# A graph attention and mixture-of-experts layer: the low half of each pair of tiles divided between VectorE and GpSimd

## The chip, the core and the metric

The kernel runs on one core of a Trainium2 chip. Five engines work side by side, each with its own queue of instructions, and wait for one another through semaphores: TensorE (PE, matrix products), VectorE (DVE), ScalarE (ACT), GpSimd (POOL) and SyncE (SP, which issues transfers). The metric is device time of one execution in microseconds (us), lower is better.

## The reference

The input is a table x of 3327 rows with 128 features and a 3327 x 3327 adjacency of zeros and ones. The graph part, which the change touches, computes

```
h    = layernorm(x)
Q, K = rows of h @ Wq.T, h @ Wk.T, each divided by its length
att  = softmax over j of (K Q^T)[i, j] where adj[i, j] > 0
prop = att @ h        (rows without a neighbour keep h)
x    = x + 0.5 * prop + 0.5 * h
```

Behind it stand a causal attention with four heads, a router and eight experts, of which each row takes two; then the sum is returned. None of that is changed.

## The kernel before, in words

The rows are padded to 26 tiles of 128, handled as 13 blocks of 256. The graph stage goes over 13 x 13 = 169 pairs: m = 13 * i + j, block i of the queries of the result against block j of the neighbours. A pair is held as 128 x 512 numbers. "A row" below means the 13 pairs with one i.

Exact products in half precision need each number as a high half (rounded to f16) and a low half (the remainder, f16 again). For each pair the engines do this, in this order:

- PE, `g_scores(m)` (L1024): six products of Q and K halves into PSUM bank m % 4.
- ACT, `g_exps(m)` (L493): exp from PSUM into Eg, two buffers in turn.
- DVE, `mask(i, p)` (L692): Em = (adjacency > 0) * Eg, both read from SBUF, into one of three buffers. It waits for the exp and until the low half of pair m - 3 has read its buffer.
- ACT, `g_highs(m)` (L498): Gh = f16 copy of Em, four buffers.
- DVE, `low_half(m)` (L699): Gl = Em - Gh, four buffers, signalled by g_low.
- PE, `g_propagate(m)` (L1037, L1039): eight products of Gh and Gl with the features, summed over a row in PSUM.

Each engine's order is fixed by the loops. PE does the scores of pair m + 3 and then the propagation of pair m. ACT does the exp of pair m and then the copy of pair m - 1. DVE does the mask of pair m and then the low half of m - 1.

Once a row is summed up, its result is finished while the next row runs. DVE does five small instructions at p = 4 and 5 (`shares_1`, `shares_2`, L713 to L720); ACT scales the sums behind its copy at p = 7 (`result_scaled`, L513); POOL adds up with four instructions of 128 x 256 f32 (`blend`, L386, L391 twice, L393); DVE takes moments at p = 12 (L725). POOL has nothing else to do in the stage. The adjacency of a row is loaded by SP into one of two slots, as soon as the masks of the row before last are done.

In the profile all small buffers of the stage have the name of the memory they lie in: Eg and Em are `tmp`, Gh, Gl and the blend's buffers are `U`, the adjacency is `adj_bytes`, the features' halves are `Qs`, the halves of Q and K are `half_bytes`, X1 is `X`.

Of the kernel before, what the change touches and what calls it, by code (L numbers as in the profile page):

```python
# [10 lines left out]
ALU = mybir.AluOpType  # L11
# [7 lines left out]
NB = NT // 2  # L19
# [10 lines left out]
HW16 = 2 * C + 1  # L30
GRING = 4
GLAG = 3
NP = NB * NB
LN_EPS = 1e-5
RMS_EPS = 1e-6
# [22 lines left out]
def wait(eng, sem, value):  # L58

    if isinstance(value, int) and value <= 0:  # L60
        return
    eng.wait_ge(sem, value)
# [19 lines left out]
def graph_ffn_program(nc, x, adj, w_small, w1, w3, w2, rope, tables, tables16, out):  # L82
    ctx = ExitStack()
    with ctx:
# [3 lines left out]
        def sem(name):  # L88
            return ctx.enter_context(nc.semaphore(name))
# [29 lines left out]
        def cut(n, rows=P):  # L119
# [30 lines left out]
        Em = [tmp[:, 2048 + 512 * k:2560 + 512 * k] for k in range(3)]  # L150
# [4 lines left out]
        Gh = [g_halves[:, 1024 * k:1024 * k + 512] for k in range(GRING)]  # L155
        Gl = [g_halves[:, 1024 * k + 512:1024 * k + 1024] for k in range(GRING)]
# [37 lines left out]
        norm_ready, turned, turned_read, h_kept = map(sem, ("norm_ready", "turned", "turned_read", "h_kept"))  # L194
        qk_done, qk_squared, sums_done, roots_done, qn_done, qn_turned, qkh_done, qkl_done = map(sem, (
            "qk_done", "qk_squared", "sums_done", "roots_done", "qn_done", "qn_turned", "qkh_done", "qkl_done"))
        g_scored, g_exp, g_masked, g_high_act, g_low, g_prop, x1_done = map(sem, (
            "g_scored", "g_exp", "g_masked", "g_high_act", "g_low", "g_prop", "x1_done"))
        h_high = sem("h_high")
        shares_ready, g_read, blend_step = sem("shares_ready"), sem("g_read"), sem("blend_step")  # L200
        stats_done, u_done = sem("stats_done"), sem("u_done")
# [45 lines left out]
        def last_filled(n):  # L247

            return [b for b, _, last in row_fills(n) if last] if n >= 0 else []
# [104 lines left out]
        def _(pool):  # L354
# [29 lines left out]
            def blend(i):  # L384
                pool.wait_ge(shares_ready, i + 1)
                pool.tensor_tensor(g_own, H1[:, 2 * i:2 * i + 2, :],  # L386
                                   gs[:, 4:6].unsqueeze(2).to_broadcast([P, 2, C]), ALU.mult).then_inc(blend_step, 1)
                pool.wait_ge(g_read, 2 * (i + 1))
                for half in range(2):
                    pool.wait_ge(blend_step, 3 * i + 1 + half)  # L390
                    pool.tensor_tensor(g_own, g_own, g_scaled[:, :, half, :], ALU.add).then_inc(blend_step, 1)  # L391
                pool.wait_ge(blend_step, 3 * i + 3)
                pool.tensor_tensor(X1[:, 2 * i:2 * i + 2, :], X1[:, 2 * i:2 * i + 2, :], g_own,  # L393
                                   ALU.add).then_inc(x1_done, 2)
            for i in range(NB):
                blend(i)

            def rope_add(i):
                pool.wait_ge(rope_parts, i + 1)
# [59 lines left out]
        def _(act):  # L459
# [30 lines left out]
            def g_exps(m):  # L490
                act.wait_ge(g_scored, m + 1)
                wait(act, g_masked, m - 1)
                act.activation(Eg[m % 2], ps[:, m % GRING, :], ACT.Exp, scale=1.0 / (UNIT * UNIT)).then_inc(g_exp, 1)  # L493

            def g_highs(m):
                act.wait_ge(g_masked, m + 1)
                wait(act, g_prop, m + 1 - GRING)
                act.activation(Gh[m % GRING], Em[m % 3], ACT.Copy).then_inc(g_high_act, 1)  # L498
# [9 lines left out]
            def result_scaled(i):  # L508
                act.wait_ge(shares_ready, i + 1)
                wait(act, x1_done, 2 * i)  # L510
                for t in range(2):
                    halves = ps[:, 4 + i % 2 * 2 + t, 0:2 * (C + 1)].rearrange("p (a c) -> p a c", a=2)[:, :, 0:C]
                    act.activation(g_scaled[:, t, :, :], halves, ACT.Copy,  # L513
                                   scale=gs[:, 2 + t:3 + t]).then_inc(g_read, 1)

            for m in range(NP):
                g_exps(m)
                if m > 0:
                    g_highs(m - 1)
                if m > NB and m % NB == 7:  # L520
                    result_scaled(m // NB - 1)
            g_highs(NP - 1)
            result_scaled(NB - 1)
# [90 lines left out]
        def _(dve):  # L614
# [73 lines left out]
            def mask(i, p):  # L688
                m = i * NB + p
                dve.wait_ge(g_exp, m + 1)  # L690
                wait(dve, g_low, m - 2)
                dve.scalar_tensor_tensor(out=Em[m % 3],  # L692
                                         in0=adj2[:, i % 2, 2 * p:2 * p + 2, :].rearrange("p t c -> p (t c)"),
                                         scalar=0.0, in1=Eg[m % 2], op0=ALU.is_gt, op1=ALU.mult).then_inc(g_masked, 1)

            def low_half(m):
                dve.wait_ge(g_high_act, m + 1)
                wait(dve, g_prop, m + 1 - GRING)
                dve.tensor_tensor(Gl[m % GRING], Em[m % 3], Gh[m % GRING], ALU.subtract).then_inc(g_low, 1)  # L699


            has, inv, keep = gs[:, 0:2], gs[:, 2:4], gs[:, 4:6]
# [7 lines left out]
            def shares_1(i):  # L710
                dve.wait_ge(g_prop, NB * (i + 1))
                wait(dve, x1_done, 2 * i)
                link(dve.tensor_scalar(has, sums_of(i), 0.0, None, ALU.is_gt))  # L713
                link(dve.scalar_tensor_tensor(out=inv, in0=sums_of(i), scalar=1.0, in1=has, op0=ALU.add,
                                              op1=ALU.subtract))
# [6 lines left out]
            def x1_moments(i):  # L722
                dve.wait_ge(x1_done, (i + 1) * 2)
                for t in range(2):
                    dve.bn_stats(st6[:, bass.ds(i * 2 + t, 1), :].rearrange("p a c -> p (a c)"),  # L725
                                 tile_of(X1, i, t)).then_inc(stats_done, 1)

            for i in range(NB):
                for k in range(2):
                    dve.wait_ge(adj_in[k], 16 * (i + 1))  # L730
                for p in range(NB):
                    mask(i, p)
                    if i > 0 or p > 0:
                        low_half(i * NB + p - 1)
                    if i > 0:
                        if p == 4:
                            shares_1(i - 1)
                        if p == 5:
                            shares_2(i - 1)
                        if p == 12:  # L740
                            x1_moments(i - 1)
            low_half(NP - 1)
            shares_1(NB - 1)
            shares_2(NB - 1)
# [241 lines left out]
        def _(pe):  # L986
# [30 lines left out]
            def g_scores(m):  # L1017
                i, j = m // NB, m % NB
                wait(pe, g_exp, m + 1 - GRING)
                parts = ((QKh, QKh), (QKh, QKl), (QKl, QKh))  # L1020
                for w in range(2):
                    jt = 2 * j + w
                    for k, (qa, ka) in enumerate(parts):
                        ins = pe.matmul(ps[:, m % GRING, w * BT:(w + 1) * BT], qa[:, 0, jt * P:(jt + 1) * P],  # L1024
                                        ka[:, 1, i * BT:(i + 1) * BT], start=(k == 0), stop=(k == len(parts) - 1))
                ins.then_inc(g_scored, 1)

            def g_propagate(m):
                i, j = m // NB, m % NB
                if j == 0:  # L1030
                    wait(pe, g_read, (i - 1) * 2)
                pe.wait_ge(g_low, m + 1)
                for w in range(2):
                    for t in range(2):
                        at = w * BT + t * P
                        bank = ps[:, 4 + i % 2 * 2 + t, :]
                        pe.matmul(bank[:, 0:HW16], Gh[m % GRING][:, at:at + P], H16[:, 2 * j + w, :],  # L1037
                                  start=(j == 0 and w == 0), stop=False, skip_group_check=True)
                        ins = pe.matmul(bank[:, 0:C + 1], Gl[m % GRING][:, at:at + P], H16[:, 2 * j + w, 0:C + 1],  # L1039
                                        start=False, stop=(j == NB - 1 and w == 1), skip_group_check=True)  # L1040
                ins.then_inc(g_prop, 1)

            pe.wait_ge(qkl_done, NB)
            pe.wait_ge(h_high, 2 * NB)
            for m in range(GLAG):
                g_scores(m)
            for m in range(NP):
                if m + GLAG < NP:
                    g_scores(m + GLAG)
                g_propagate(m)  # L1050
# [269 lines left out]
```

## Time and profile before

| what | value |
|---|---|
| median of 3 runs | 1196.05 us (1195.84 to 1198.48) |
| the profiled execution | 1197.34 us, its span 1194.6 us |
| PE busy | 1043.4 us (87%) |
| DVE busy | 801.6 us (67%) |
| ACT busy | 624.1 us (52%) |
| POOL busy | 385.0 us (32%) |
| graph stage, first scores to last blend | 90.7 to 345.7 us of the span |

The shares of busy time are means over stages that differ. The graph stage takes about a fifth of the span; what a change there is worth is read from its own windows. A line of the timeline gives the start, the duration, the engine and the line of the kernel, then output and input with their sizes; "x2" stands for two instructions in one line, and a bracket at its end for idle time and who ended it.

### The profile page before, as it was taken

How to read it: one execution, taken by the hardware profiler on the slowest of the kernel's cores; microseconds unless marked ns; L12 is line 12 of the kernel's file. 1: busy time of each engine (PE TensorE's matmuls, PEld its weight loads, DVE VectorE, ACT ScalarE, POOL GpSimd, SP SyncE). 2: the span in 40 equal slices, each digit the busy share in tenths (PEclk: the TensorE clock that was granted, in tenths of full speed). 3: DMA queues.
4: the chain of work that ended last, by engine and by line, in shares of the span. 5: the costliest groups of instructions: out<-in, count | busy, mean ns of one | idle time of the engine just before them, and what ended most of it. 6: DMA issues, size and time to landing. Idle time of an engine off the chain costs nothing.

```text
span 1194.6 us, 24210 instructions
## 1 busy us (share of the span) xinstructions
PE 1043.4 (87%) x8658; PEld 714.0 (60%) x8658; DVE 801.6 (67%) x1525; ACT 624.1 (52%) x906; POOL 385.0 (32%) x337
## 2 busy tenths in 40 slices
PE   3539999999957488999999999999479999999998
PEld 2428788787846233344333343323259999999997
DVE  5558999999969474677777767835554444444444
ACT  1328787877843223444444444565235555555554
POOL 3340221212126503122101100432325555555554
PEclk9769999999989788899999999999679999999999
DMA  8002354444501330000000000010000000000000
GB/s 336 0 0 116 124 222 154 192 185 161 225 5 40 73 123 1 1 1 1 1 1 1 1 1 1 1 53 1 0 1 0 0 1 0 1 0 0 1 31 26
DMA packets 11781, 62.10 MB, mean 52 GB/s; under 512 B 1216, under 2 KB 6208, under 8 KB 7872
## 3 DMA queue, kind: packets, MB, share of 16 engines
q1 hardware_dynamic: 11712, 61.19, 13.7%
q8 instruction: 42, 0.69, 0.2%
q14 instruction: 27, 0.22, 0.1%
HBM read 55.65 MB, written 1.70 MB: 48 GB/s over the span
## 4 chain that ended last, share of the span: by engine, by line
PE 68%; DVE 13%; issue 10%; POOL 4%; ACT 3%; DMA 0%; DVEq 0%; POOLq 0%; ACTq 0%; SPq 0%
PE ps L1223 17%; PE ps L1140 13%; PE ps L1234 8%; PE ps L1119 7%; PE ps L1087 6%; PE ps L1024 5%; PE ps L1037 4%; DVE U L699 3%; DVE cm L785 3%; PE ps L1002 2%; PE ps L1039 2%; POOL tmp L401 1%; PE ps L1151 1%; POOL half_bytes L405 1%; PE ps L1011 1%
## 5 line engine op out<-in xcount | busy, mean ns | idle before, releaser
L557 ACT ACTIVATE tmp<-ps 128x1024 f32<-128x1024 f32 (+1 forms) x182 | 180.6, 993 | 224.9 <-PE ps L1119 178.0
L785 DVE TENSOR_REDUCE cm<-ps 128x2 f32<-128x512 f32 (+1 forms) x364 | 225.0, 668 | 105.0 <-PE ps L1087 104.1
L1223 PE MATMUL ps<-adj_bytes 128*128 (+1 forms) x1872 | 224.9, 276 | 12.7 <-DVE tmp L920 6.9
L450 POOL TENSOR_TENSOR H<-tmp,H 128x768 f16<-128x768 f32 x104 | 171.0, 1645 | 152.6 <-ACT H L598 152.6
L920 DVE TENSOR_TENSOR tmp<-ps,tmp 128x768 f32<-128x768 f32 x104 | 99.6, 958 | 157.6 <-ACT tmp L593 157.6
L1223 PEld LDWEIGHTS ps<-adj_bytes 128*128 128x128 f16 x1872 | 180.7, 99 | 33.6 <-issue 7.1
L1140 PE MATMUL ps<-tmp,V 128*64 128x512 f32 (+1 forms) x728 | 195.2, 615 | 2.2 <-ACT tmp L557 1.9
L598 ACT ACTIVATE H<-tmp 128x768 f16<-128x768 f32 x104 | 87.7, 843 | 124.6 <-DVE tmp L920 124.6
L1037 PE MATMUL ps<-Qs,U 128*128 128x257 f16 x676 | 131.5, 275 | 18.3 <-DVE U L699 18.0
L1024 PE MATMUL ps<-half_bytes 128*128 128x256 f16 x1014 | 139.3, 275 | 1.4 <-DVE half_bytes L683 1.4
L699 DVE TENSOR_TENSOR U<-tmp,U 128x512 f16<-128x512 f32 x169 | 133.2, 788 | 0.0
L417 POOL TENSOR_TENSOR H<-H,zr 128x512 f32<-128x512 f32 x26 | 26.5, 1039 | 329.8 <-DVE zr L812 329.8
L692 DVE SCALAR_TENSOR_TENSOR tmp<-adj_bytes,tmp 128x512 f32<-128x512 int32 x169 | 122.3, 724 | 4.1 <-ACT tmp L493 2.8
L1234 PE MATMUL ps<-adj_bytes,H 128*128 128x128 f16 x1872 | 122.2, 220 | 2.8 <-POOL H L450 2.8
L1039 PE MATMUL ps<-Qs,U 128*128 128x129 f16 x676 | 122.3, 221 | 0.0
L493 ACT ACTIVATE tmp<-ps 128x512 f32<-128x512 f32 x169 | 100.7, 596 | 32.6 <-PE ps L1024 32.6
L1234 PEld LDWEIGHTS ps<-adj_bytes,H 128*128 128x128 f16 x1872 | 113.6, 98 | 5.8 <-POOL H L450 3.4
L1087 PE MATMUL ps<-Ks,Qs 128*128 128x256 f16 (+1 forms) x728 | 110.8, 277 | 5.1 <-DVE cm L785 5.1
L498 ACT ACTIVATE U<-tmp 128x512 f16<-128x512 f32 x169 | 105.6, 625 | 17.0 <-DVE tmp L692 16.3
L1119 PE MATMUL ps<-Qs,Ks 128*128 128x512 f16 (+1 forms) x364 | 112.9, 382 | 1.3 <-DVEq L807 1.3
L1119 PEld LDWEIGHTS ps<-Qs,Ks 128*128 128x128 f16 x364 | 22.9, 98 | 147.8 <-ACT tmp L557 89.2
L593 ACT ACTIVATE tmp<-ps 128x768 f32<-128x768 f32 x104 | 84.2, 810 | 31.7 <-PE ps L1223 25.5
(121 smaller groups left out, 1138.2 us busy)
## 6 DMA issues: line engine op xcount, KB each, us to landing
adj_bytes<-in_adj SPq DMA_DIRECT2D x26, 1664.0 KB, 10.1
half_bytes<-in_w SPq DMA_DIRECT2D x3, 1536.0 KB, 7.1
adj_bytes<-in_rope SPq DMA_DIRECT2D x1, 3328.0 KB, 10.6
Qs<-half_bytes SPq DMA_DIRECT2D x12, 144.0 KB, 2.9
X<-in_x SPq DMA_DIRECT2D x2, 448.0 KB, 4.7
out<-U SPq DMA_DIRECT2D x1, 896.0 KB, 3.6
Ks<-half_bytes SPq DMA_DIRECT2D x6, 144.0 KB, 2.6
X<-in_x SPq DMA_DIRECT2D x2, 384.0 KB, 4.6
```

The lines of the kernel that those rows point to most:

```text
L450: pool.tensor_tensor(hhl[u], hh_[u], hhh[u], ALU.subtract).then_inc(gated_low, 1)
L557: act.activation(dst, pair, ACT.Exp, scale=SCALE).then_inc(e_ready, 1)
L699: dve.tensor_tensor(Gl[m % GRING], Em[m % 3], Gh[m % GRING], ALU.subtract).then_inc(g_low, 1)
L785: dve.tensor_reduce(cm[:, t, 2 * g:2 * g + 2, j:j + 1].rearrange("p h j -> p (h j)"), row_bank(a_seen)[:, 0:2 * keys].rearrange("p (h k) - ...
L1024: ins = pe.matmul(ps[:, m % GRING, w * BT:(w + 1) * BT], qa[:, 0, jt * P:(jt + 1) * P], ka[:, 1, i * BT:(i + 1) * BT], start=(k == 0), sto ...
L1037: pe.matmul(bank[:, 0:HW16], Gh[m % GRING][:, at:at + P], H16[:, 2 * j + w, :], start=(j == 0 and w == 0), stop=False, skip_group_check=True)
L1039: ins = pe.matmul(bank[:, 0:C + 1], Gl[m % GRING][:, at:at + P], H16[:, 2 * j + w, 0:C + 1], start=False, stop=(j == NB - 1 and w == 1), s ...
L1087: ins = pe.matmul(bank[:, h * keys:(h + 1) * keys], Qs[:, b, 2 * g + h, t * P:(t + 1) * P], Ks[:, g, j * BT:j * BT + keys], start=not diag ...
L1119: ins = pe.matmul(out_, Ks[:, g, j * BT + u * P:j * BT + (u + 1) * P], Qs[:, i, 2 * g:2 * g + 2, q0:BT], start=True, stop=k >= 2)
L1140: ins = pe.matmul(dst, V[:, 2 * j + u, g, :], src, start=k == 0, stop=k == slots(i) - 1, skip_group_check=True)
L1223: ins = pe.matmul(dst, wa[:, e * HW + c * P:e * HW + (c + 1) * P], fa[:, bass.ts(i, BT)], start=(q == 0), stop=(q == len(parts) - 1))
L1234: ins = pe.matmul(ps[:, 6 + u, t * C:(t + 1) * C], ha[u][:, c * BT + t * P:c * BT + (t + 1) * P], wa[:, (e * HC + c) * C:(e * HC + c + 1) ...
```

## The change

DVE's low half covers columns 0 to 383 of the 512 of a pair. Columns 384 to 511 are done by POOL, in a new function `low_rest`, with a signal of its own, g_low_pool. PE waits for both signals before it propagates a pair, and DVE's mask waits for both before it overwrites a buffer of Em. POOL's order is written out anew: `low_rest` for each pair, and `blend` of the row before behind the pair with m % 13 = 8; the last blend stands at the end as before.

```diff
+G_OWN = 384
@@ POOL
-            for i in range(NB):
-                blend(i)
+            def low_rest(m):
+                pool.wait_ge(g_high_act, m + 1)
+                wait(pool, g_prop, m + 1 - GRING)
+                pool.tensor_tensor(Gl[m % GRING][:, G_OWN:512], Em[m % 3][:, G_OWN:512], Gh[m % GRING][:, G_OWN:512],
+                                   ALU.subtract).then_inc(g_low_pool, 1)
+            for m in range(NP):
+                low_rest(m)
+                if m >= NB and m % NB == 8:
+                    blend(m // NB - 1)
+            blend(NB - 1)
@@ DVE
                 wait(dve, g_low, m - 2)
+                wait(dve, g_low_pool, m - 2)
...
-                dve.tensor_tensor(Gl[m % GRING], Em[m % 3], Gh[m % GRING], ALU.subtract).then_inc(g_low, 1)
+                dve.tensor_tensor(Gl[m % GRING][:, 0:G_OWN], Em[m % 3][:, 0:G_OWN], Gh[m % GRING][:, 0:G_OWN],
+                                  ALU.subtract).then_inc(g_low, 1)
@@ PE
                 pe.wait_ge(g_low, m + 1)
+                pe.wait_ge(g_low_pool, m + 1)
```

On POOL the stage before begins behind two fills of Ks; L386, L391 and L393 are a blend, and the names in brackets are the signals that an instruction waits for:

```order
L379 MEMSET Ks 32x6656
L381 MEMSET Ks 4x6656 [waits pool_step]
L386 TENSOR_TENSOR U<-H,gs 128x256 [waits shares_ready]
L391 TENSOR_TENSOR U<-U 128x256 [waits blend_step,g_read]
L391 TENSOR_TENSOR U<-U 128x256 [waits blend_step]
L393 TENSOR_TENSOR X<-X,U 128x256 [waits blend_step]
```

The same place now, where L399 is `low_rest` and L387 to L394 are a blend:

```order
L380 MEMSET Ks 32x6656
L382 MEMSET Ks 4x6656 [waits pool_step]
L399 TENSOR_TENSOR U<-tmp,U 128x128 [waits g_high_act] x4
L399 TENSOR_TENSOR U<-tmp,U 128x128 [waits g_prop,g_high_act] x18
L387 TENSOR_TENSOR U<-H,gs 128x256 [waits shares_ready]
L392 TENSOR_TENSOR U<-U 128x256 [waits blend_step,g_read]
L392 TENSOR_TENSOR U<-U 128x256 [waits blend_step]
L394 TENSOR_TENSOR X<-X,U 128x256 [waits blend_step]
L399 TENSOR_TENSOR U<-tmp,U 128x128 [waits g_prop,g_high_act] x13
```

Each blend now stands between two runs of 13 `low_rest`, in one queue with them, and no longer starts with the signal of the shares.

On PE a pair's scores (L1024) and the start of its neighbour's propagation (L1037, L1039) read like this before:

```order
L1037 MATMUL ps<-Qs,U 128x257
L1039 MATMUL ps<-Qs,U 128x129
L1024 MATMUL ps<-half_bytes 128x256 [waits g_exp]
L1024 MATMUL ps<-half_bytes 128x256 x5
L1037 MATMUL ps<-Qs,U 128x257 [waits g_low]
```

And now:

```order
L1049 MATMUL ps<-Qs,U 128x257
L1051 MATMUL ps<-Qs,U 128x129
L1035 MATMUL ps<-half_bytes 128x256 [waits g_exp]
L1035 MATMUL ps<-half_bytes 128x256 x5
L1049 MATMUL ps<-Qs,U 128x257 [waits g_low_pool,g_low]
```

Nothing moved on PE; the first product of a propagation waits for POOL's signal too.

## Rows read from the trace of the kernel before

**Rows 1.** Windows of one period; busy us of each engine (instructions), clock, DMA.

```profile
core 0: us, PE busy (x) PEld busy (x) DVE busy (x) ACT busy (x) POOL busy (x), PEclk, DMA share, GB/s
...
233.29:252.46 19.17, 17.75 (x185) 15.45 (x183) 18.99 (x34) 15.34 (x29) 3.79 (x5) 1.00 0.46 181
```

**Rows 2.** Page, groups: count, busy, mean ns, idle time ahead and who ended it.

```profile
L1037 PE MATMUL ps<-Qs,U 128*128 128x257 f16 x676 | 131.5, 275 | 18.3 <-DVE U L699 18.0
```

**Rows 3.** Timeline of DVE, undisturbed: start, duration, engine, line, operation.

```profile
259.13 0.68 DVE L692 SCALAR_TENSOR_TENSOR tmp<-adj_bytes,tmp 128x512 f32<-128x512 int32 x1
259.74 0.68 DVE L699 TENSOR_TENSOR U<-tmp,U 128x512 f16<-128x512 f32 x1
260.34 0.68 DVE L692 SCALAR_TENSOR_TENSOR tmp<-adj_bytes,tmp 128x512 f32<-128x512 int32 x1
```

**Rows 4.** Timeline of PE, scores (L1024) and starts of propagations (L1037).

```profile
254.06 0.28 PE L1037 MATMUL ps<-Qs,U 128*128 128x257 f16 x1 [0.41 <-DVE U L699]
...
258.06 0.28 PE L1037 MATMUL ps<-Qs,U 128*128 128x257 f16 x1 [0.77 <-DVE U L699]
...
258.74 0.82 PE L1024 MATMUL ps<-half_bytes 128*128 128x256 f16 x6
...
260.07 0.82 PE L1024 MATMUL ps<-half_bytes 128*128 128x256 f16 x6
...
261.39 0.82 PE L1024 MATMUL ps<-half_bytes 128*128 128x256 f16 x6
```

**Rows 5.** Timeline of DVE and POOL during a blend.

```profile
252.46 1.00 POOL L386 TENSOR_TENSOR U<-H,gs 128x256 f32<-128x256 f32 x1 [14.16 <-DVE gs L720]
...
252.90 1.10 DVE L699 TENSOR_TENSOR U<-tmp,U 128x512 f16<-128x512 f32 x1
...
253.92 0.68 DVE L692 SCALAR_TENSOR_TENSOR tmp<-adj_bytes,tmp 128x512 f32<-128x512 int32 x1
...
254.45 1.87 POOL L391 TENSOR_TENSOR U<-U 128x256 f32<-128x256 f32 x2 [1.00 <-ACT U L513]
...
254.53 1.22 DVE L699 TENSOR_TENSOR U<-tmp,U 128x512 f16<-128x512 f32 x1
...
255.66 1.21 DVE L692 SCALAR_TENSOR_TENSOR tmp<-adj_bytes,tmp 128x512 f32<-128x512 int32 x1
...
256.47 0.99 POOL L393 TENSOR_TENSOR X<-X,U 128x256 f32<-128x256 f32 x1
...
256.80 1.21 DVE L699 TENSOR_TENSOR U<-tmp,U 128x512 f16<-128x512 f32 x1
...
257.93 0.68 DVE L692 SCALAR_TENSOR_TENSOR tmp<-adj_bytes,tmp 128x512 f32<-128x512 int32 x1
```

**Rows 6.** Timeline of POOL, the last blend, with DVE idle.

```profile
342.48 0.61 POOL L386 TENSOR_TENSOR U<-H,gs 128x256 f32<-128x256 f32 x1 [8.35 <-DVE gs L720]
343.35 1.52 POOL L391 TENSOR_TENSOR U<-U 128x256 f32<-128x256 f32 x2 [0.26 <-ACT U L513]
```

**Rows 7.** Groups by line with one shape each, POOL and then DVE.

```profile
L450 POOL TENSOR_TENSOR H<-tmp,H 128x768 f16<-128x768 f32 x104 | 171.0, 1645 | 152.6 <-ACT H L598 152.6
L417 POOL TENSOR_TENSOR H<-H,zr 128x512 f32<-128x512 f32 x26 | 26.5, 1039 | 329.8 <-DVE zr L812 329.8
...
L401 POOL TENSOR_TENSOR tmp<-tmp 128x512 f32<-128x512 f32 x13 | 16.5, 1266 | 14.6 <-DVE tmp L768 12.3 <-POOL half_bytes L405 2.2
...
L405 POOL TENSOR_TENSOR half_bytes<-tmp,half_bytes 128x512 f16<-128x512 f32 x3 | 3.5, 1154 | 3.6 <-DVE tmp L768 1.9 <-ACT half_bytes L540 1.7
...
L920 DVE TENSOR_TENSOR tmp<-ps,tmp 128x768 f32<-128x768 f32 x104 | 99.6, 958 | 157.6 <-ACT tmp L593 157.6
```

**Rows 8.** Timeline of ACT, exp (L493) and copy (L498).

```profile
259.60 0.60 ACT L493 ACTIVATE tmp<-ps 128x512 f32<-128x512 f32 x1 [0.33 <-PE ps L1024]
260.09 0.62 ACT L498 ACTIVATE U<-tmp 128x512 f16<-128x512 f32 x1
```

**Rows 9.** Windows, the stage behind: columns as in rows 1.

```profile
380.00:400.00 20.00, 14.07 (x73) 11.40 (x71) 15.93 (x26) 6.63 (x16) 13.62 (x12) 1.00 0.13 31
```

More of the change, by code:

```diff
@@ L196, in graph_ffn_program @@
             "qk_done", "qk_squared", "sums_done", "roots_done", "qn_done", "qn_turned", "qkh_done", "qkl_done"))
-        g_scored, g_exp, g_masked, g_high_act, g_low, g_prop, x1_done = map(sem, (
-            "g_scored", "g_exp", "g_masked", "g_high_act", "g_low", "g_prop", "x1_done"))
+        g_scored, g_exp, g_masked, g_high_act, g_low, g_low_pool, g_prop, x1_done = map(sem, (
+            "g_scored", "g_exp", "g_masked", "g_high_act", "g_low", "g_low_pool", "g_prop", "x1_done"))
         h_high = sem("h_high")
```

## The prediction

> **What bounds the kernel now.** I read the windows first, over one row of 13 pairs of the graph stage. Its period is 19.17 us, in which DVE is busy for 18.99 us, PE for 17.75 and POOL for 3.79, at a granted clock of 1.00 [rows 1]. The reader is to see that DVE is full and PE is not quite. The page then says what PE waits for: ahead of L1037 it sat 18.3 us, of which 18.0 for DVE's L699, the line that is changed [rows 2]. So a DVE made shorter by itself would pay here. The rest of the kernel is untouched.
>
> Next the timeline, for the pace of each engine without disturbance. On DVE a mask (M) and a low half (L) start 0.60 to 0.61 us apart (259.13, 259.74, 260.34), so 1.21 us a pair [rows 3]. On PE the scores of two neighbouring pairs start at 258.74 and 260.07, 1.33 us apart (1.325 over several pairs), which is 17.2 us for 13 [rows 4]. DVE's 13 pairs take 15.7 us of 19.17. Most of the rest is a collision with POOL, and that is the row to study.
>
> While POOL runs the four instructions of a blend, DVE's starts go from 0.60 apart to 1.02 (252.90 to 253.92), 1.13 (254.53 to 255.66), 1.14 and 1.13 [rows 5]. The two engines alternate: POOL's L386 (252.46) is recorded at 1.00 us, and alone, where DVE has no work at the stage's end, at 0.61 [rows 5, 6]. Each waits until the other's instruction is through. DVE loses 0.42, 0.53, 0.53 and 0.53 us, 2.01 a row, and POOL gets in after one DVE instruction each time, though DVE's next had already been issued (255.66, before the instruction of 254.53 ended at 255.75).
>
> What part of a POOL instruction does DVE lose? The two L391 take 1.52 us alone, 0.76 each [rows 6]; L401, the same kind with 512 columns, 1.266 [rows 7]. (1.266 - 0.76) / 256 gives 1.98 ns a column, and 256 columns are 0.51 us, near the 0.53 lost. L386 and L417 (0.61 for 256, 1.039 for 512) give 1.68 ns, 0.43 for 256 columns, against 0.42 lost. So DVE loses the part that goes with the columns, and the fixed part of about 0.2 us is hidden.
>
> **The change part by part.**
>
> *DVE's shorter half.* 128 columns fewer. L920 (768 columns, 0.958) against L699 undisturbed (512, 0.68) is 1.07 ns a column [rows 3, 7], so 0.137 us a pair and 13 x 0.137 = 1.78 a row saved. L goes from 0.603 to 0.466.
>
> *POOL's quarter (R).* No instruction of this size stands in the trace. The nearest of its kind (f32 less f16, to f16) are L405 with 512 columns, 1.154 us, and L450 with 768, 1.645 [rows 7]: 1.92 ns a column and 0.17 fixed, so R takes about 0.42 alone, of which 0.245 goes with its columns. Both of DVE's large instructions read two SBUF operands, as those in [rows 5] do. The bounds on what R takes from DVE are 0 (it finds gaps) and 0.42 (all of it); the blend rows say the column part, so I take 0.244 a pair, 3.17 a row. The pair on DVE becomes 0.603 + 0.466 + 0.244 = 1.313, where it was 1.21: the engine that was to be relieved has more to wait for than it gives away.
>
> The Trainium skill, "SBUF — State Buffer", section "Who interferes with whom", says that a DVE instruction with two SBUF inputs and a GpSimd one that reads SBUF exclude each other for the whole instruction. By its letter R would cost DVE 0.42 a pair, and the sum below would be about 1247. The alternation in the rows agrees with the exclusion, and the 0.53 lost to an instruction of 0.76 does not agree with the whole length.
>
> *Slack.* DVE is idle for 19.17 - 18.99 = 0.18 of the row; I let 0.2 be used up first.
>
> *The queue on POOL.* blend now sits behind R of the ninth pair (m%13 = 8), and R(9), R(10), R(11) wait behind it; PE's propagation of pair 9 waits for R(9) through the new signal, and DVE's M(12) too, since Em has three buffers. By alternation, from L(8) on: blend 1, M(10), blend 2, L(9), blend 3, M(11), blend 4, L(10), R(9), M(12), R(10), L(11), R(11), M(13). R(9) thus ends about 0.53 + 0.60 + 0.53 + 0.47 + 0.24 = 2.4 us after L(9), where PE would have begun. DVE goes on with pairs scored ahead; M(12) loses about 0.1 for the signal. M(13) needs the scores of 13, which PE does only after propagating 9. From R(9)'s end: signal 0.06 (DVE's end at 254.00 to PE at 254.06), propagation 0.68 (258.06 to 258.74), scores to the start of the exp 0.86 (258.74 to 259.60), exp 0.60, signal 0.06 [rows 4, 5, 8]: 2.26 us. DVE fills 0.10 + 0.60 + 0.24 + 0.47 + 0.24 = 1.65 of it. The stall is 0.6, and ACT's copy of pair 12 behind the late exp adds 0.07: 0.77 a row with the 0.1. Bounds: 0 if the rings hide it, 2.4 if all of PE's delay reaches the row.
>
> *Everything else.* Row 0 has no blend; there DVE's 1.313 stays under PE's 1.325: nothing. Away from the blend the way from one propagation to that four pairs later is 2.2 us to the mask (as above), mask 0.68, signal and copy 0.7, R 0.3, L 0.55, signal 0.06, 4.5 us against 4 x 1.313 = 5.25: it doesn't bind. The additional waits on PE and DVE sit on instructions that are there anyway, and the SP queue's loads keep their signal (the masks), so they are costed at nothing, bounded by 0.06 a pair, the signal above (10 us over 169 pairs). The last blend stands where it stood.
>
> *Sum.* A row: 3.17 - 1.78 - 0.2 + 0.77 = 1.96 us more. Rows 1 to 12: 23.5. The profiled execution took 1197.34 us (span 1194.6); 1220.8 on its scale. It was 1.29 above the median of 1196.05, so I forecast 1219.5.
>
> **The rivals.**
>
> *The queue hides (0.12).* As forecast, but R(9) comes in time or the scored pairs suffice: 1.19 a row, 14.3 in all, about 1210. For it: three pairs are scored ahead. Against: the schedule above uses these up.
>
> *POOL holds DVE off for all of R (0.09).* 0.42 in place of 0.244, 13 x 0.176 x 12 = 27.5 more: about 1247. For it: no row shows so small an instruction. Against: the column rates of two kinds fit what was lost.
>
> *R costs DVE nothing: faster (0.07).* R runs while DVE sits in an instruction's fixed part or waits for its copy. Then a row loses 1.78 (17.39 left, just over PE's 17.2) and pays the queue's 0.77: 12 x 1.01 = 12.1 less, about 1184. The kernel is faster where R's price is below (1.78 - 0.77) / 13 = 0.078 us a pair. Against: DVE has no gaps to speak of, and four of four POOL instructions in a row took their toll.
>
> *No change that can be measured (0.05).* R's price and the queue together come to DVE's saving: 1196. With the queue as priced it needs R at 0.08 to 0.09 us, a third of what the column rate says.
>
> **How the numbers follow.** The forecast's own case has 0.67: with 0.20 to 0.28 for R and 0.3 to 1.2 for the queue a row is 0.9 to 2.9 longer (2.60 - 1.98 + 0.3, and 3.64 - 1.98 + 1.2), so 1207 to 1230. The range of 1203 to 1240 takes in the case of the hidden queue and part of the way to the full hold, and leaves out about 0.2. Slower by over 0.3% (3.6 us, about what a measurement of this kernel can tell from no change) is 0.67 + 0.12 + 0.09 = 0.88, within it 0.05, faster 0.07.
>
> **What would show it.** The changed kernel's period of a row should be about 21.1 us (from 19.17), with DVE still nearly without idle time and PE's busy time per row as it was. R, when it has to wait, should be recorded well over 0.42 us, and either M or L of each pair at about 0.24 over its own length (0.68, and 0.55 for 384 columns). PE should stand once a row for 2 us or more, released by POOL, and DVE then for about 0.6, released by ACT's exp. If M and L keep their undisturbed lengths, the step on R is wrong and the kernel is faster. If PE's wait for POOL is long and DVE doesn't stand, the queue term is wrong. A fall of the granted clock in PE's longer waits would make all of it too low; in 380 to 400 us PE is busy for only 14.07 of 20 us at a clock of 1.00 [rows 9], so I expect none.

## The result, and the profile after

The changed kernel takes 1229.66 us (median of 4 runs, 1227.67 to 1230.84), where the kernel before, run beside it, takes 1196.33: 33.3 us more, a ratio of 1.0273 with a 95% interval of 1.0254 to 1.0293. The forecast was 1219.5 in a range of 1203 to 1240. The side and the range hold. The forecast itself is 10 us short, and that part has a cause of its own, found below.

The profiled execution took 1227.67 us, its span 1225.9. Its groups that answer to [rows 2, 5], by line: count, busy us, mean ns of one, then idle time ahead and who ended it.

```profile
L1049 PE MATMUL ps<-Qs,U 128*128 128x257 f16 x676 | 136.4, 282 | 40.2 <-POOL U L399 36.1
L399 POOL TENSOR_TENSOR U<-tmp,U 128x128 f16<-128x128 f32 x169 | 98.0, 585 | 147.1 <-ACT U L507 147.1
...
L702 DVE SCALAR_TENSOR_TENSOR tmp<-adj_bytes,tmp 128x512 f32<-128x512 int32 x169 | 128.5, 760 | 22.3 <-issue 7.8
L709 DVE TENSOR_TENSOR U<-tmp,U 128x384 f16<-128x384 f32 x169 | 136.6, 808 | 0.0
```

L709, DVE's low half, has a quarter fewer columns than L699 had and takes longer: 808 ns on average, where the page of before has 788. Ahead of L1049, PE now waits for DVE for only 3.8 us (18.0 us of L699 in [rows 2]), but for POOL's quarter for 36.1 us, twice as long in all.

DVE's timeline away from the blend shows why, beside [rows 3]:

```profile
287.56 0.78 DVE L709 TENSOR_TENSOR U<-tmp,U 128x384 f16<-128x384 f32 x1
288.26 0.68 DVE L702 SCALAR_TENSOR_TENSOR tmp<-adj_bytes,tmp 128x512 f32<-128x512 int32 x1
288.87 0.78 DVE L709 TENSOR_TENSOR U<-tmp,U 128x384 f16<-128x384 f32 x1
289.57 0.68 DVE L702 SCALAR_TENSOR_TENSOR tmp<-adj_bytes,tmp 128x512 f32<-128x512 int32 x1
...
295.25 0.55 DVE L709 TENSOR_TENSOR U<-tmp,U 128x384 f16<-128x384 f32 x1
```

Where POOL's quarter (R, as in the prediction) doesn't meet it, the low half takes 0.55 us (13 of the 169); else 0.78 or more. That is 0.23 more against 0.13 saved (0.68 to 0.55), and a pair takes 1.31 us (288.26 to 289.57) in place of 1.21.

Around a blend, DVE and PE read as follows (R is L399, "x3" three of them in one line):

```profile
259.01 1.08 DVE L709 TENSOR_TENSOR U<-tmp,U 128x384 f16<-128x384 f32 x1
259.63 1.95 POOL L399 TENSOR_TENSOR U<-tmp,U 128x128 f16<-128x128 f32 x3
...
260.50 0.80 DVE L702 SCALAR_TENSOR_TENSOR tmp<-adj_bytes,tmp 128x512 f32<-128x512 int32 x1 [0.41 <-POOL U L399]
260.51 0.27 PE L1049 MATMUL ps<-Qs,U 128*128 128x257 f16 x1 [3.00 <-POOL U L399]
...
261.18 1.13 PE L1035 MATMUL ps<-half_bytes 128*128 128x256 f16 x6
...
263.12 0.69 DVE L702 SCALAR_TENSOR_TENSOR tmp<-adj_bytes,tmp 128x512 f32<-128x512 int32 x1 [0.73 <-issue]
...
263.39 1.49 PE L1035 MATMUL ps<-half_bytes 128*128 128x256 f16 x6
```

PE stands for 3.00 us (the bracket at 260.51) until the first R behind the blend is done; it does so in each of the 12 rows that have a blend (36.1 us in 12 waits). The scores behind it take 1.13 and then 1.49 us, where [rows 4] has 0.82. The windows say what that is. First a row with this effect and one without, each from one blend to the next, beside [rows 1]; then 2 us at a time through the event:

```profile
core 0: us, PE busy (x) PEld busy (x) DVE busy (x) ACT busy (x) POOL busy (x), PEclk, DMA share, GB/s
255.48:278.28 22.80, 19.48 (x185) 16.19 (x183) 20.26 (x34) 15.33 (x29) 11.04 (x18) 0.93 0.38 150
299.50:320.69 21.19, 17.88 (x185) 15.26 (x183) 20.00 (x34) 15.39 (x29) 11.42 (x18) 1.00 0.42 162
...
258.00:260.00 2.00, 0.00 (x0) 0.00 (x0) 2.00 (x2) 0.77 (x2) 1.86 (x3) 1.00 0.00 0
260.00:262.00 2.00, 1.49 (x14) 1.31 (x15) 1.58 (x4) 0.00 (x0) 1.58 (x3) 0.89 0.00 0
262.00:264.00 2.00, 2.00 (x13) 1.53 (x12) 1.27 (x4) 1.11 (x2) 0.47 (x1) 0.50 0.89 233
264.00:266.00 2.00, 2.00 (x18) 1.63 (x16) 0.97 (x2) 1.09 (x2) 0.10 (x1) 0.76 1.00 426
266.00:268.00 2.00, 2.00 (x24) 1.82 (x23) 1.98 (x4) 1.48 (x4) 0.85 (x2) 1.00 1.00 426
```

Behind PE's 3 us the granted clock goes to 0.50 (1.2 GHz) for some 3 us, though PE is fully busy again, and comes back. Of the eleven stretches from one blend to the next, six take 21.2 us with the clock at full speed and five 22.7 to 22.8 with such a fall. [rows 1] has 19.17.

### The profile page after: what moved, and what is told of

Read it like the earlier page. It is cut to its first block, busy times and chain, and to the rows that moved or that the text cites. A ratio compares the mean times of both kernels' runs of the same rounds, so it can differ in the third digit from the quotient of the medians.

```text
span 1225.9 us, 24714 instructions
## 1 busy us (share of the span) xinstructions
PE 1052.4 (86%) x8658; PEld 715.4 (58%) x8658; DVE 815.6 (67%) x1525; ACT 624.9 (51%) x906; POOL 481.8 (39%) x506
## 4 chain that ended last, share of the span: by engine, by line
PE 62%; DVE 14%; POOL 9%; issue 9%; ACT 5%; DVEq 0%; DMA 0%; POOLq 0%; ACTq 0%
PE ps L1235 16%; PE ps L1152 13%; PE ps L1246 8%; PE ps L1131 7%; PE ps L1099 6%; PE ps L1035 3%; DVE U L709 3%; DVE cm L796 3%; PE ps L1049 2%; POOL U L392 2%; DVE tmp L702 2%; PE ps L1013 2%; POOL U L399 1%; PE ps L1051 1%; POOL tmp L410 1%
## 5 line engine op out<-in xcount | busy, mean ns | idle before, releaser
L1049 PE MATMUL ps<-Qs,U 128*128 128x257 f16 x676 | 136.4, 282 | 40.2 <-POOL U L399 36.1
L399 POOL TENSOR_TENSOR U<-tmp,U 128x128 f16<-128x128 f32 x169 | 98.0, 585 | 147.1 <-ACT U L507 147.1
L1035 PE MATMUL ps<-half_bytes 128*128 128x256 f16 x1014 | 144.5, 281 | 1.4 <-DVE half_bytes L692 1.4
L702 DVE SCALAR_TENSOR_TENSOR tmp<-adj_bytes,tmp 128x512 f32<-128x512 int32 x169 | 128.5, 760 | 22.3 <-issue 7.8
L709 DVE TENSOR_TENSOR U<-tmp,U 128x384 f16<-128x384 f32 x169 | 136.6, 808 | 0.0
L1051 PE MATMUL ps<-Qs,U 128*128 128x129 f16 x676 | 126.7, 226 | 0.0
L507 ACT ACTIVATE U<-tmp 128x512 f16<-128x512 f32 x169 | 106.0, 627 | 22.7 <-DVE tmp L702 22.7
```

Source lines behind the costliest of these rows:

```text
L702: dve.scalar_tensor_tensor(out=Em[m % 3], in0=adj2[:, i % 2, 2 * p:2 * p + 2, :].rearrange("p t c -> p (t c)"), scalar=0.0, in1=Eg[m % 2], ...
L709: dve.tensor_tensor(Gl[m % GRING][:, 0:G_OWN], Em[m % 3][:, 0:G_OWN], Gh[m % GRING][:, 0:G_OWN], ALU.subtract).then_inc(g_low, 1)
```

## The experiments

Three causes now stand beside one another: R's collision with DVE (0.23 against 0.13 us a pair), the queue behind the blend, and the clock. The first four runs take them apart, the next four measure what is left when one or two are gone. The kernel before took 1197.48 us (median of 7) beside the first four and 1197.93 (of 13) beside the others.

**The blend spread over the queue.** The blend is cut into its four instructions, and each stands behind the R of another pair:

```diff
...
-                if m >= NB and m % NB == 8:
-                    blend(m // NB - 1)
+                if m >= NB and m % NB in (6, 8, 9, 10):
+                    blend_part(m // NB - 1, (6, 8, 9, 10).index(m % NB))
```

> As the changed kernel, but the four instructions of a blend stand apart in POOL's queue: behind the quarter (R) of the pairs with m % 13 = 6, 8, 9 and 10, so no R waits behind more than one of them. Theory: POOL's R costs DVE its column part (0.24 us a pair against 0.137 saved), and the queue behind the blend costs the rest, partly by letting the granted clock fall while PE stands. Then PE no longer stands for 3 us, the clock stays at 1.00, a row takes about 20.4 us and the whole about 1210. Rival: the queue has little to do with it and R alone makes the loss; then the time stays within 5 us of 1229.7, with rows of 21.2 us or more.

Measured: 1205.77 us, 1.0077 (1.0042 to 1.0111) of the kernel before. Rows take 20.00 us, all with the clock at 1.00. One of them in a window (columns as above: length, busy us of PE, of PEld, which is PE's loading of weights, of DVE, ACT and POOL, then clock and DMA):

```profile
231.43:251.43 20.00, 18.44 (x185) 14.89 (x183) 19.65 (x35) 15.29 (x29) 12.61 (x18) 1.00 0.43 170
```

So 24 us of the 33 hang on where the blend stands in POOL's queue, and R's own price is what remains: 0.83 us a row, 8.3 us by the medians, some 4 less than the theory gave. (In the two traces the stage, from the first mask to the end of the last low half, is 257.7 us against 247.6: 10.1 us. Medians of a few runs differ from the traces by some us here and below.)

**PE kept busy while it stands.** Ahead of the propagation that waits, PE does products into the free bank that the next scores overwrite:

```diff
...
+                if m >= NB and j_again(m) and m + GLAG + 1 < NP:
+                    for _ in range(3):
+                        g_again(m + GLAG + 1)
                 g_propagate(m)
```

> As the changed kernel, but where PE stands (ahead of the propagation of the pair with m % 13 = 9, rows 1 to 11) it does three times six additional products of 128 x 256 into the free bank of the next scores, which overwrite them: about 2 of the 3 us that it stands. Theory: rows of 22.8 us differ from rows of 21.2 by the granted clock that falls after PE stood. Then the clock stays at 1.00, all rows take about 21.2 us, and the whole about 1221. Rival: the long rows have another cause (a late load, ACT) and the clock only shows it; then rows of 22.8 us stay, and the time is 1229 or, as PE has more to do, above.

Measured: 1219.40 us, 1.0189 (1.0153 to 1.0225). PE has 18 more products in a row, and the kernel is 10.3 us faster than the changed one. PE still waits for POOL, but for 1.05 us in place of 3.0 in these rows, which all take 21.2 us, and over the stage the clock is at 1.00. The windows of one row and of most of the stage:

```profile
237.47:258.67 21.20, 19.85 (x202) 17.02 (x201) 20.02 (x33) 15.39 (x29) 11.46 (x17) 1.00 0.41 162
...
100.00:330.00 230.00, 216.38 (x2193) 186.57 (x2191) 217.99 (x360) 168.99 (x308) 122.13 (x184) 1.00 0.42 164
```

Nothing else was touched, and the rows of 22.8 us are gone with the falls of the clock, so the long rows are the clock's: 10.3 us by the medians, 7.9 in the stage of the two traces (279.3 to 271.4 us), which is five falls of 1.6. The time is also the forecast's 1219.5 almost to the number; the forecast was for a kernel whose clock doesn't fall. That the two agree so closely is luck, as its terms below show.

**POOL's quarter as a memset.**

```diff
-                pool.tensor_tensor(Gl[m % GRING][:, G_OWN:512], Em[m % 3][:, G_OWN:512], Gh[m % GRING][:, G_OWN:512],
-                                   ALU.subtract).then_inc(g_low_pool, 1)
+                pool.memset(Gl[m % GRING][:, G_OWN:512], 0.0).then_inc(g_low_pool, 1)
```

> As the changed kernel, but POOL's R is a memset of the same 128 columns, which reads nothing from SBUF (the low half of columns 384 to 511 is zero); the signals and the queue stay. Theory: what lengthens DVE's instructions is that both engines read two operands from SBUF. Then L of 384 columns takes 0.55 us in nearly all pairs, a row loses 1.8 us of DVE's time and gets 0.4 to 0.8 of the queue back, and the whole is 1180 to 1192, faster than the kernel before. Rival: any POOL instruction, a writing one too, holds DVE off; then L stays near 0.7 to 0.78 us and the time above 1210.

Measured: 1210.12 us, 1.0105 (1.0070 to 1.0140). The mechanism is as the theory has it, the time isn't; it is the rival's. DVE's low half is back at 0.55 us (145 of the 169) while POOL writes (0.20 us each), and lengthens only under the blend, as its timeline shows:

```profile
195.18 0.69 DVE L701 SCALAR_TENSOR_TENSOR tmp<-adj_bytes,tmp 128x512 f32<-128x512 int32 x1 [0.17 <-ACT tmp L501]
195.79 0.55 DVE L708 TENSOR_TENSOR U<-tmp,U 128x384 f16<-128x384 f32 x1
...
204.06 1.08 DVE L708 TENSOR_TENSOR U<-tmp,U 128x384 f16<-128x384 f32 x1
```

A memset of 0.20 us is also a shorter instruction than R, which could explain the same. But it doesn't wait for DVE either: all 169 are recorded at 0.19 to 0.21 us, even where one begins within a mask, whereas the next run's R of 8 columns, as short when it meets nothing, is held until the mask is through (0.51 here, up to 0.64). First the memset, then that R of the next run:

```profile
198.28 0.69 DVE L701 SCALAR_TENSOR_TENSOR tmp<-adj_bytes,tmp 128x512 f32<-128x512 int32 x1
198.37 0.20 POOL L399 MEMSET U<- 128x128 f16 x1 [1.12 <-ACT U L506]
...
246.37 0.68 DVE L702 SCALAR_TENSOR_TENSOR tmp<-adj_bytes,tmp 128x512 f32<-128x512 int32 x1
246.59 0.51 POOL L399 TENSOR_TENSOR U<-tmp,U 128x8 f16<-128x8 f32 x1 [1.39 <-ACT U L507]
```

So on POOL's side it is the reading that collides with the mask and the low half; DVE's side, two operands from SBUF, was the same throughout. It doesn't hold for every instruction of DVE: ahead of the stage, in the trace of the kernel before, a TENSOR_SCALAR of 4 columns, 0.17 us by itself, doesn't end before POOL's memset of Ks does (72.23 and 72.20):

```profile
66.57 5.63 POOL L379 MEMSET Ks<- 32x6656 f16 x1
67.02 5.21 DVE L674 TENSOR_SCALAR ss<-ss 128x4 f32<-128x4 f32 x1 [2.39 <-ACT ss L481]
...
82.05 0.17 DVE L674 TENSOR_SCALAR ss<-ss 128x4 f32<-128x4 f32 x1 [2.00 <-ACT ss L481]
```

But the row did not get shorter; two of them in windows:

```profile
130.10:149.52 19.42, 17.39 (x184) 15.64 (x183) 17.61 (x34) 15.13 (x29) 6.32 (x17) 1.00 0.46 179
...
251.60:271.82 20.22, 18.16 (x180) 15.91 (x179) 17.64 (x33) 15.13 (x29) 6.06 (x17) 0.94 0.45 177
```

DVE is busy for 17.6 us of a row and no longer the bound. PE is, busy for 17.39 us and standing for 2.03 behind the blend (20.4 us in 10 waits), which together is the 19.42 of a row at full clock. I had priced the queue by what DVE loses; once DVE is relieved, all of PE's standing goes into the row, and the clock falls on top: of the eleven stretches from one blend to the next, five take 19.4 us and six 21.1, some 10 us in all; without them I estimate this run at about 1200.

**A quarter of 8 columns.**

```diff
-G_OWN = 384
+G_OWN = 504
```

> As the changed kernel, with the border at column 504: POOL does 8 columns of each pair, DVE 504. Theory: R takes from DVE what goes with its columns, here 0.015 us a pair, and DVE saves 0.009; only the queue behind the blend is left, with or without falls of the clock: 1199 to 1213. Rival: POOL's instruction holds DVE off for the fixed part too, about 0.17 us a pair; then rows are 2.3 us longer on top of that, and the whole is 1224 or more.

Measured: 1217.72 us, 1.0159 (1.0114 to 1.0205), above the theory's range and below the rival's. DVE's timeline says that the rival is wrong all the same: its low half keeps its length (0.69 us) beside an R that takes 0.20.

```profile
239.14 0.69 DVE L702 SCALAR_TENSOR_TENSOR tmp<-adj_bytes,tmp 128x512 f32<-128x512 int32 x1
239.75 0.69 DVE L709 TENSOR_TENSOR U<-tmp,U 128x504 f16<-128x504 f32 x1
```

Two rows in its windows, columns as before:

```profile
192.44:212.98 20.54, 17.56 (x180) 15.38 (x179) 19.37 (x34) 15.34 (x29) 7.95 (x17) 0.98 0.43 168
212.98:236.42 23.44, 20.46 (x187) 17.22 (x185) 19.47 (x33) 15.33 (x29) 7.94 (x17) 0.87 0.41 160
```

What was too small is the queue: with no R to speak of, a row still takes 20.54 us, 1.37 more than before, where I had 0.77. PE stands for 2.9 us here (29.0 us in 10 waits). The clock falls again: the window of 23.44 us, at 0.87, takes in two falls, and from one blend to the next six stretches take 20.5 to 20.6 us and five 22.0 to 22.2.

**The blend spread, and a memset.** Both diffs above together.

> The blend spread as in e1, and POOL's quarter a memset that reads nothing as in e3 (low half of columns 384 to 511 zero): DVE's saving alone, with neither the collision of reads nor the queue. Theory: DVE's row of 18.9 us of work falls by 1.8 to 17.2, level with PE's 17.2, so rows of 17.6 to 18.2 us and 1177 to 1185 in all; e3 lost its gain to PE standing behind the blend. Rival: a shorter DVE is worth little since PE paces half of a row; then rows stay at 18.8 or more, and the time at 1190 or above.

Measured: 1179.33 us, 0.9846 (0.9820 to 0.9871), rows of 17.89:

```profile
236.40:254.29 17.89, 17.60 (x184) 15.44 (x182) 17.32 (x34) 15.26 (x28) 6.34 (x18) 1.00 0.50 193
```

That is as the theory had it, and its window shows PE and DVE both nearly full. A quarter of the low half off DVE is worth 18.6 us by the medians (1.28 a row, 15.4 over 12 rows), if its place costs DVE nothing. Against the spread blend with a real R (20.00), reading costs 2.1 us a row, more than those 1.28.

**The rows' result added by DVE.** No work of the pairs goes to POOL; instead the blend leaves POOL and ACT, and DVE does it at p = 6, 7 and 8:

```diff
...
+                    if k < 2:
+                        ins = dve.scalar_tensor_tensor(
+                            out=x1, in0=g_result(i)[:, t, k * (C + 1):k * (C + 1) + C], scalar=inv[:, t:t + 1], in1=x1,
+                            op0=ALU.mult, op1=ALU.add)
...
+                    else:
+                        ins = dve.scalar_tensor_tensor(out=x1, in0=tile_of(H1, i, t), scalar=keep[:, t:t + 1], in1=x1,
+                                                       op0=ALU.mult, op1=ALU.add)
```

> The kernel before, with all 512 columns on DVE, and the blend taken from POOL and ACT: DVE adds a row's result to X1 itself, by six instructions of 128 columns (four of them read PSUM and one SBUF operand) at p = 6, 7 and 8. Theory: POOL's four instructions cost DVE 2.0 us a row by the collision; six of about 0.2 us cost 1.2, so rows of about 18.3 us (from 19.17) and about 1186. Rival: the collision is not what DVE lost, or small instructions cost more than 0.33 us each; then 1196 or more.

Measured: 1191.33 us, 0.9948 (0.9930 to 0.9965): faster than both kernels, by about half of what was expected. Rows take 18.59 us, and two of the new instructions take 0.52 (213.35 to 213.87), 1.56 for the six, not 1.2, in DVE's timeline:

```profile
213.35 0.60 DVE L706 SCALAR_TENSOR_TENSOR X<-ps,gs,X 128x128 f32<-128x128 f32 x2
213.87 0.68 DVE L667 SCALAR_TENSOR_TENSOR tmp<-adj_bytes,tmp 128x512 f32<-128x512 int32 x1
```

The window of one of its rows:

```profile
241.11:259.70 18.59, 17.92 (x184) 15.37 (x183) 18.42 (x40) 14.74 (x27) 0.00 (x0) 1.00 0.47 185
```

The direction is the opposite of the change that was made: work taken from POOL and given to the engine that is the bound, and the bound gets shorter, since POOL's four instructions cost it 2.0 us [rows 5].

**Half of each pair to POOL, blend spread.** As the first run, with G_OWN = 256.

> The blend spread as in e1, with the border at column 256, so that POOL does half of each pair. Theory: what R takes and what DVE saves both go with the columns, so the loss of a row over the kernel before, 0.83 us in e1 (20.0 against 19.17), about doubles: rows of 20.8 us, 1216 in all. Rival: the loss is a price per POOL instruction (signal, change of turns); then rows stay at 20.0 us or fall, and the time is 1206 or less.

Measured: 1218.81 us, 1.0157 (1.0132 to 1.0183), rows of 21.1 us. The first 128 columns cost 0.83 us a row, the next 128 cost 1.1: the loss goes with the columns, and is not a price per instruction. DVE's low half says it of each pair; it takes 0.41 us where R doesn't meet it and 0.89 where it does:

```profile
248.05 0.41 DVE L716 TENSOR_TENSOR U<-tmp,U 128x256 f16<-128x256 f32 x1
...
248.99 0.89 DVE L716 TENSOR_TENSOR U<-tmp,U 128x256 f16<-128x256 f32 x1
```

That is 0.48 us for 256 columns, twice the 0.23 for 128. R itself takes 0.67 us there where it meets nothing.

**The quarter without a blend on POOL.** The changed kernel with the blend on DVE as above.

> The changed kernel (border at 384) with the blend done by DVE as in e6, so that POOL has nothing but R. Theory: no queue, PE never stands for long, the clock stays at 1.00, and R's own net price shows: e6 and 0.8 us a row more, rows of about 19.1 us and about 1196. Rival: without a blend R fits into DVE's gaps; then e8 is at e6 or below.

Measured: 1199.53 us, 1.0012 (0.9996 to 1.0028) of the kernel before, rows of 19.48 us, none of PE's waits over 0.3 us:

```profile
245.97:265.45 19.48, 18.27 (x185) 14.97 (x184) 19.27 (x41) 14.63 (x26) 7.70 (x14) 1.00 0.45 176
```

That is 0.4 a row above the 19.1 expected, since the run with DVE's blend alone came out at 18.59 and not at 18.3. Against that run R costs 0.9 us a row and 8.2 us by the medians, the same as with the blend spread. R's price doesn't hang on the blend.

## Why the prediction was right, and where it was short

The 33 us divide as follows, beside the terms of the forecast: by the medians, and by the length of the stage in the traces (first mask to the end of the last low half: 247.6 us before, 257.7 with the blend spread, 271.4 with PE kept busy, 279.3 in the changed kernel).

| term | forecast | by medians | by the traces | from |
|---|---|---|---|---|
| R against DVE's saving, after the slack | 14.3 (1.19 a row) | 8.3 | 10.1 (0.83 a row) | blend spread against before |
| the queue behind the blend, at full clock | 9.2 (0.77 a row) | 13.6 | 13.8 (1.2 a row) | PE kept busy against blend spread |
| fall of the granted clock | 0, "I expect none" | 10.3 | 7.9 (five falls of 1.6) | changed kernel against PE kept busy |
| sum | 23.5 | 32.2 | 31.8 | |

The measured 33.3 is against a median of before of 1196.33, the medians here are against 1197.48, which is the difference to 32.2. The first two terms miss by 6.0 down and 4.4 up (by the traces 4.2 and 4.6) and nearly cancel, which is luck, so the forecast's distance is the third.

- *DVE is the bound, and a shorter DVE would pay.* Right: 18.6 us where the relief cost nothing. Of the 1.78 a row it gave 1.28, with PE then busy for 17.60 of 17.89.
- *R takes from DVE the part that goes with its columns.* Right in kind and nearly in size: 0.23 us on the low half that meets it, against 0.244. Over a row it was too large. The net price of 0.83 with 1.78 saved and 0.2 of slack makes 2.8 us for R, not 3.17. The row with the blend spread (231.43 to 251.43) shows why: ten of its thirteen low halves take 0.78, three keep 0.55. Of those three R's one falls beside DVE's moments at the row's end and lengthens nothing; the other two do not come free, but lengthen a mask (0.83 for 0.68) and a small instruction (0.42, where before it takes 0.17):

```profile
238.18 0.83 DVE L709 SCALAR_TENSOR_TENSOR tmp<-adj_bytes,tmp 128x512 f32<-128x512 int32 x1
238.94 0.55 DVE L716 TENSOR_TENSOR U<-tmp,U 128x384 f16<-128x384 f32 x1
...
239.79 0.42 DVE L738 TENSOR_SCALAR gs<-gs 128x2 f32<-128x2 f32 x1
...
240.72 0.55 DVE L716 TENSOR_TENSOR U<-tmp,U 128x384 f16<-128x384 f32 x1
```

  That is 10 x 0.23 + 0.15 + 0.25 = 2.7. So too in the changed kernel: ahead of the low half of 0.55 at 295.25 a small instruction (L730, 294.12) takes 0.38 us, 0.16 before.
- *The queue.* Right in place and kind: PE stands once a row, released by POOL, and DVE twice behind it. It was too small. PE stands for 3.0 us and not 2.4. The mask of pair 12, which waits for R(9), lost 0.41 us and not 0.1. The mask of pair 13 stood for 0.42 at full clock, with DVE's moments of 0.40 us ahead of it, which the schedule had left out; the trace names no releaser:

```profile
306.84 0.69 DVE L702 SCALAR_TENSOR_TENSOR tmp<-adj_bytes,tmp 128x512 f32<-128x512 int32 x1 [0.42 <-issue]
```

  That is 0.83 of the 1.2. The rest is not idle time but work of DVE that took longer: 20.00 us busy in the row of 21.19, against 19.65 in the row of 20.00 with the blend spread. About 0.2 of it is the blend's first instruction, which lengthens a DVE instruction by 0.42 when the blend stands in one piece (299.88, 1.10 us for 0.68) and by 0.2 when spread (242.71, 0.88). As the run with the memset showed, a queue that holds PE is to be priced on PE also, if the change itself makes DVE shorter.
- *The clock.* This step failed. I took PE's busy share of 14.07 in 20 us at a clock of 1.00 [rows 9] as leave for a long wait. But there PE's waits are many and short; the longest in that window that names a releaser is 0.84 us. The changed kernel makes one wait of 3.0 us a row. PE's busy share is even higher, 17.88 of 21.19, and still the clock falls in five of the eleven stretches. Nor did the trace before bear the share out; 20 us on, PE is busier and the clock lower:

```profile
420.00:440.00 20.00, 14.31 (x70) 6.42 (x69) 15.21 (x27) 1.61 (x2) 0.00 (x0) 0.80 0.44 165
```

  A share doesn't tell the length of one wait. The Trainium skill, "TensorE: Matmul & The Clock Gate", section "HAM oscillation — how this bites in real kernels", says of a kernel whose bursts of products wait for loads that the waits throttle the engine, so that the next burst begins slow; the trace agrees, with a wait for POOL in place of loads (scores of 1.49 us behind the wait, 0.82 before it). Such a fall should have been a rival. Why the same wait of 3.0 us brings the clock down in one row and not in the next was not settled.
- *The exclusion.* The Trainium skill, "SBUF — State Buffer", section "Who interferes with whom", has a DVE instruction with two SBUF inputs collide with a GpSimd one that reads SBUF, not with one that only writes. The trace agrees: 0.78 us beside R, 0.55 beside the memset. For the length of the hold the measurement decides: R takes 0.43 us where it meets nothing, and DVE lost 0.23 of it.
- *Row 0.* No cost was forecast; from the first mask to that of the next row it took 16.89 us, 16.79 before. Right.

## What to carry to other kernels

Work moved from a full engine to an idle one helps only if the idle one doesn't take from the full one what it needs. Look first, in the profile before, at what happens to DVE's instructions while POOL reads: here each of POOL's columns cost DVE more than a column of its own. In an in-order queue a new short instruction that somebody waits for inherits everything that stands ahead of it; spreading four instructions over four places was worth 24 us. And when a change makes TensorE stand once for long, instead of often for short, read its clock behind that wait.

## What the runs showed of the hardware that was not expected

- A single wait of PE of 3.0 us a row brought the granted clock from 1.00 to 0.50 for some 3 us in five of the first eleven waits, waits of 2.9 us (the quarter of 8 columns) in five of eleven, waits of 2.0 us (the memset run) in six of eleven, and the eleven waits of 1.05 us behind additional products in none. 18 products a row into a bank that the next scores overwrite kept it at 1.00 and made the kernel 10 us faster by the medians.
- POOL's subtraction takes 0.43 us alone with 128 columns, 0.67 with 256 and 0.20 with 8, and a memset of 128 columns 0.20. DVE's low half loses 0.23 us to the first, 0.48 to the second, and to the others nothing that shows in its lines. The subtraction in its turn waits for DVE's mask, the memset doesn't. A DVE TENSOR_SCALAR of 4 columns, however, did not end before a memset of 5.63 us was through.
